# Scales staged in the last bytes of up's weights, x's second batch loaded with the first, scale products one slot later, 24 more warm-up transposes

## The chip, the cores and the metric

One NeuronCore of one Trainium2 chip runs the whole program. The metric is device time in microseconds (us) of one execution. Three executions of the kernel before took 1244.17, 1242.5 and 1244.18 us, median 1244.17. TensorE is the matrix engine (PE in the profile, with its weight loads as PEld), VectorE is DVE, ScalarE is ACT, GpSimd is POOL, and SyncE (SP) issues nearly all transfers; SPq is its queue of DMA issues.

## The reference, cut to what matters

The input x is 128 samples x 32 positions x 512 features. Two blocks are added to it.

Block 0: for each sample, position h has its own state-space kernel of 512 taps, made from the parameters `log_dt`, `C`, `log_A_real`, `A_imag` and `D` (exponentials, sines and cosines); the 512 features are convolved causally with it, masked by the sample's length, and go through a 512x512 base matrix plus a soft mixture of eight rank-16 adapters with thresholded gates. The result is added to x and gives x1.

Block 1: x1 goes through a 512x512 matrix plus the sample's own rank-16 adapter, and then through a gated feed-forward net of width 1792:

```
w_eff = w * (su @ sv)            # for gate, up and down, rank 4
d = silu(x @ gate_eff.T) * (x @ up_eff.T)
out = x1 + d @ down_eff.T
```

So each of the weights gate, up and down (up and gate 1792x512) is first multiplied, element by element, with a rank-4 product `su @ sv` of "scales".

## The kernel before, in words

Everything is float32 made of two reduced parts ("high" by a ScalarE copy, "low" by a VectorE subtraction), and three TensorE products per block of a matrix product (`split3`).

The first stage ("slots", some 290 us) does block 0 and, in its gaps, prepares block 1's weights. It has 32 slots s, one for each position h. All engines run their own list of work in a written order, tied by semaphores:

- TensorE (L1681 on): `conv(s)`, 12 matmuls of the Toeplitz tile `toep` with the split x `ut_r`; then `mixture(s-6)`, `lora_and_gates(s-1)`, each fourth slot a transposition; in the slots of `GU_SLOTS` four small matmuls that make the scales of one pair of gate's or up's blocks, in the slots of `DN_SLOTS` two for down; then `base(s-4)`, 12 matmuls.
- VectorE (L1301 on): the low half of x for the next slot (`u_low(s+1)`), the mask on the convolution's result (`mask_y`), `make_x1(s-6)`, `y_low(s)`, `add_low_part`, the gates each fourth slot, and in the slots of `GU_SLOTS` and `DN_SLOTS` the products weight times scale (L1274, L1279).
- ScalarE (L829 on): `u_high(s+1)`, `y_high(s)`, small copies; in slot 0 also the high part of the base matrix (L844).
- GpSimd (L672 on): four sums and differences of blocks of each scaled weight, then from L699 32 gathers of adapter rows (L689), one after another.
- SP (L524 on): in iteration s it waits until `conv(s)` has ended and loads `toep(s+2)` from DRAM, then stores scaled blocks (of the slot before) and combinations (of two slots before), stores and loads chunks of down (`store_down`, `load_down`), and at s = 9, 13, ... stores a finished batch of x1 (`store_x1`) and loads a batch of x (`load_x`, L440). A batch is four positions, 1 MB, in one of three slots of `xa`. Batch b is first read by `u_high(4b)`, in slot 4b-1. The chunks of down go through four places of `dstage`; chunk c+4 is loaded into the place of chunk c, two slots after c was scaled.

Before the slots stands a start: VectorE and ScalarE make phases, sines and decays of the kernels of positions 0 to 15; `kernels(0)` (L1596) turns them into the kernels' values in PSUM; `kernel_high(0)` and `kernel_low(0)` split them, SP stores them to DRAM (L470) and reads them back as `toep(0)` and `toep(1)` (L474). TensorE fills the time with transposes of the identity (`keep_busy`, L1592): 26 before `kernels(0)`, 64 after. ScalarE's order there is: phase products, high part of the scales (L767, L768), high parts of two weights (L771, L772), `u_high(0)`, `u_high(1)`, `kernel_high(0)`. VectorE's order is: `kernel_low(0)`, phases of positions 16 to 31, `u_low(0)`, `u_low(1)`, two low parts, and the low part of all scales (L1180), which raises `s_tsp`.

The raw scales lie at bytes 65536 to 78848, in the second and third slots of `xa`; so SP waits for `s_tsp` (L480) before it loads x's batches 1 and 2. Gate and up lie at 0 and 28672, seven pairs of 4096 bytes each; pairs 0 to 3 are loaded at the start, pairs 4 to 6 in iterations 9 and 11. The row `dpad` (the parameter D, used by `kernels`) lies in pair 4 of up's place.

After the slots, four groups of samples go through block 1: unit stage, products, down. TensorE is busy there nearly all the time, and the change has no line in it.

Of the kernel before, what the change touches and what calls it, by code (L numbers as in the profile page):

```python
# [6 lines left out]
F32 = mybir.dt.float32  # L7
# [62 lines left out]

GU_SLOTS = (1, 2, 3, 5, 6, 7, 9, 10, 11, 13, 14, 15, 17, 18)
DN_SLOTS = (22, 23, 25, 26, 29, 30, 31)
NGU = 2 * PAIRS
# [23 lines left out]
def build(nc, t):  # L97
    ctx = ExitStack()
    with ctx:
# [3 lines left out]
        def place(name, shape, dt, offset):  # L103

            with ExitStack() as st:
                if offset:
                    st.enter_context(nc.sbuf_tensor(f"below_{name}", [P, offset // 4], F32))
                return st.enter_context(nc.sbuf_tensor(name, shape, dt))
# [23 lines left out]

        scales_raw = place("scales_raw", [P, SC_ALL], F32, 65536)
        scales_h = place("scales_h", [P, SC_ALL], F32R, 78848)
        base_raw = place("base_raw", [P, KD, DIM], F32, 150848)
# [48 lines left out]
        em1 = place("em1", [P, SEQ], F32, 27008)  # L184
        dpad = place("dpad", [1, SEQ * LC], F32, 45056)
        k_r = [k_r0, place("k_r1", [LA, 2, HQ, LC], F32R, 53248)]
# [240 lines left out]
        def _(sp):  # L427
# [3 lines left out]
            sp.dma_start(ident[:], t["ident"]).then_inc(s_cst, 16)  # L431
            sp.dma_start(dpad[:], t["d_row"]).then_inc(s_cst, 16)
            sp.dma_start(len_i[:], t["lengths"].partition_broadcast(P)).then_inc(s_cst, 16)
# [12 lines left out]
            load_x(0)  # L446
            sp.dma_start(base_raw[:], t["base_wt"].rearrange("(k p) n -> p k n", p=P)).then_inc(s_w0, 16)
            sp.dma_start(bias1[:], t["bias1_cols"]).then_inc(s_b1, 16)
            sp.dma_start(blockmask[:], t["blockmask"]).then_inc(s_b1, 16)
# [3 lines left out]

            def load_gate_up(pr):
                for m, name in enumerate(("gate_wt", "up_wt")):
                    sp.dma_start(gu[m][:, pr], t[name].rearrange("(k p) (r i) -> p r k i", p=P, r=PAIRS)[:, pr]
                                 ).then_inc(s_big[pr], 16)

            for pr in range(FIRST_PAIRS):
                load_gate_up(pr)  # L460

# [17 lines left out]
            load_toep(1)  # L479
            sp.wait_ge(s_tsp, 1)  # L480
            for b in range(1, XSLOTS):
                load_x(b)

# [40 lines left out]
            for s in range(SEQ + 6):  # L524
                if s < SEQ - 2:
                    sp.wait_ge(conv_done, s + 1)
                    load_toep(s + 2)
                if s == K_SLOT + 1:
                    store_kernels(1)
                    sp.wait_ge(s_k, 2)  # L530
                    load_gate_up(FIRST_PAIRS)
# [197 lines left out]
        def _(act):  # L729
# [25 lines left out]
            def kernel_high(j):  # L755
# [8 lines left out]
            products(theta_l, ph_l, 1)  # L764
            act.wait_ge(s_scl, 16)
            act.wait_ge(s_cst, 16 * 7)
            act.activation(scales_h[:, 0:SHORT], scales_raw[:, 0:SHORT], ACT.Copy, scale=pick[:, 1:2])  # L767
            act.activation(scales_h[:, SHORT:SC_ALL], scales_raw[:, SHORT:SC_ALL], ACT.Copy, scale=pick[:, 3:4]  # L768
                           ).then_inc(s_thi, 1)
            act.wait_ge(s_w0, 48)  # L770
# [54 lines left out]
            u_high(1)  # L825
            kernel_high(0)
            sines(1)
            decays(1)
# [196 lines left out]
        def _(dve):  # L1025
# [129 lines left out]
            phases_begun(1)  # L1155
            dve.wait_ge(s_cst, 16 * 7)
            step(dve.tensor_copy(len_f[:], len_i[:]))
# [19 lines left out]

            dve.wait_ge(s_thi, 1)
            for n0, n1, n in ((0, SHORT, 0), (SHORT, SC_ALL, 2)):
                last = dve.scalar_tensor_tensor(scales_r[:, n0:n1], scales_raw[:, n0:n1], pick[:, n:n + 1],  # L1180
                                                scales_h[:, n0:n1].bitcast(F32), ALU.mult, ALU.add)
            last.then_inc(s_tsp, 1)

# [117 lines left out]
            for s in range(SEQ):  # L1301
# [19 lines left out]
                if s == K_SLOT:  # L1321
                    kernel_low(1)
                if s == 3:
                    row_indices()
# [256 lines left out]
        def _(pe):  # L1581
# [10 lines left out]
            def keep_busy(n):  # L1592
                for _ in range(n):
                    pe.transpose(sc[0][:, 0:P], ident[:], ident[:])

            def kernels(j):  # L1596
                pe.wait_ge(s_fac, j + 1)
                if j:
                    pe.wait_ge(hwt_done, 1)
                pe.matmul(ps_k[j][0:LA, :], ident[0:1, 0:LA], dpad[:, j * DIM:(j + 1) * DIM], start=True, stop=False)  # L1600
                for h in range(HQ):
                    last = pe.matmul(ps_k[j][0:LA, h * LC:(h + 1) * LC], pfac[j][:, h, :], decay[j][:, h, LA:NDEC],
                                     start=False, stop=h == HQ - 1)
                last.then_inc(s_k, 1)

            pe.wait_ge(s_cst, 16 * 7)
            pe.wait_ge(s_sin, 1)
            keep_busy(26)
            kernels(0)
            keep_busy(64)  # L1610

# [69 lines left out]
            for s in range(SEQ):  # L1681
# [5 lines left out]
                if s >= HB and s % HB == 1:  # L1687
                    transpose_h(s // HB - 1)
                if s == 1:
                    pe.wait_ge(s_tsp, 1)  # L1690
# [240 lines left out]
```

## Time and profile before

| what | value |
|---|---|
| median of three executions | 1244.17 us |
| the profiled execution | 1244.55 us |
| its span, first to last instruction | 1242.7 us |
| TensorE busy | 1183.0 us, 95% of the span |
| VectorE busy | 926.6 us, 75% |
| ScalarE busy | 524.5 us, 42% |
| GpSimd busy | 193.0 us, 16% |
| mean granted TensorE clock | 0.991 |
| chain that ended last | PE 75%, DVE 13%, ACT 5%, DMA 4% |
| moved by DMA | 219.41 MB, mean 177 GB/s |

The chain that ended last is followed back from the last instruction to what released each step. In the page's picture of 40 slices of 31 us, TensorE is busy 3, 6, 8 and 9 tenths in the first four slices and 9 in nearly all that follow, and the granted clock is 9, 8, 9, 9 tenths in the first four; the DMA engines are at 8 tenths there. The DMA part of the chain (4%) belongs for the most part to one line, the loads of x.

### The profile page before, as it was taken

What the parts mean: (1) busy time and instruction counts of PE and PEld (TensorE: products, weight loads), DVE (VectorE), ACT (ScalarE), POOL (GpSimd) and SP (SyncE); (2) the same over time, 40 slices, a digit from 0 to 9 for tenths busy, and PEclk for the clock granted to TensorE, in tenths of its full rate; (3) what the DMA queues carried; (4) which work ended last, traced back from release to release, by engine and by line L of the source; (5) the groups of instructions that cost most, each with busy time, mean ns of one, the idle gap of its engine ahead of it and who ended that gap; (6) DMA issues with size and microseconds to landing.
All of it is one profiled execution on the core that took longest, in us unless ns stands there. A gap on an engine that the chain in (4) does not pass through costs nothing.

```text
span 1242.7 us, 15540 instructions
## 1 busy us (share of the span) xinstructions
PE 1183.0 (95%) x5676; PEld 991.0 (80%) x5676; DVE 926.6 (75%) x1499; ACT 524.5 (42%) x954; POOL 193.0 (16%) x205
## 2 busy tenths in 40 slices
PE   3689999999989999999999999999999999999998
PEld 2578888887878877888888788878887888888886
DVE  7686665764899999838777896577779938777876
ACT  7422222242644455535334463543435525343443
POOL 0143347100000007300000270000005500000000
PEclk9899999999999999999999999999999999999999
DMA  8558877764277579522333785133348731333663
GB/s 287 177 187 271 292 241 240 255 223 140 87 235 246 191 254 346 194 85 77 108 87 101 254 290 184 35 93 89 98 122 311 231 124 51 89 98 96 209 231 133
DMA packets 120111, 219.41 MB, mean 177 GB/s; under 512 B 11234, under 2 KB 61538, under 8 KB 114275
## 3 DMA queue, kind: packets, MB, share of 16 engines
q1 hardware_dynamic: 114658, 210.02, 51.7%
q0 software_dynamic: 5376, 8.40, 2.1%
q8 instruction: 46, 0.75, 0.3%
q14 instruction: 31, 0.25, 0.1%
HBM read 172.08 MB, written 46.30 MB: 176 GB/s over the span
## 4 chain that ended last, share of the span: by engine, by line
PE 75%; DVE 13%; ACT 5%; DMA 4%; issue 2%; SPq 1%; DVEq 0%; ACTq 0%
PE bank_d L1587 18%; PE bank_c L1587 18%; PE bank_a L1587 17%; PE bank_b L1587 10%; PE ps_base L1587 6%; PE ps_conv L1587 3%; DMA xa<-in_x_t 3%; DVE z_r L1028 2%; ACT z_r L731 1%; PE ps_ag L1632 1%; DVE w_r L1028 1%; DVE act L1434 1%; ACT ph_h L738 1%; DVE act_r L1028 1%; DVE x1t L1216 1%
## 5 line engine op out<-in xcount | busy, mean ns | idle before, releaser
L1587 PE MATMUL bank_d<-z_r,w_r 128*128 128x512 f32 x672 | 163.1, 392 | 3.1 <-DVE u L1508 3.1
L1587 PE MATMUL bank_c<-z_r,w_r 128*128 128x512 f32 x672 | 161.9, 390 | 3.3 <-DVE u L1488 3.2
L1587 PE MATMUL bank_a<-z_r,w_r 128*128 128x512 f32 x672 | 161.5, 389 | 0.0
L1587 PEld LDWEIGHTS bank_d<-z_r,w_r 128*128 128x128 f32 x672 | 127.0, 189 | 30.0 <-issue 3.5
L1587 PEld LDWEIGHTS bank_c<-z_r,w_r 128*128 128x128 f32 x672 | 125.8, 188 | 31.2 <-issue 5.3
L689 POOL DMA_INDIRECT low_raw<-in_lora_a,ia_u x96 | 96.7, 1007 | 330.1 <-DVE bg_r L1028 301.8
L1587 PEld LDWEIGHTS bank_a<-z_r,w_r 128*128 128x128 f32 x672 | 125.9, 188 | 26.0
L1028 DVE TENSOR_TENSOR w_r<-w_r 128x512 fp32r<-128x512 f32 x196 | 131.0, 685 | 0.1
L731 ACT ACTIVATE act_r<-act 128x512 fp32r<-128x512 f32 x140 | 88.2, 631 | 83.5 <-PE bank_c L1587 25.5
L1028 DVE TENSOR_TENSOR act_r<-act,act_r 128x512 fp32r<-128x512 f32 x140 | 97.4, 698 | 20.6 <-ACT act_r L731 20.2
L731 ACT ACTIVATE w_r<-w_r 128x512 fp32r<-128x512 f32 x196 | 110.9, 620 | 3.3 <-DMA w_r<-gate_up_scratch 3.3
L1587 PE MATMUL ps_base<-yt_r,base_r 128*128 128x512 f32 x360 | 92.2, 407 | 5.0 <-DVE x1t L1216 5.0
L983 ACT ACTIVATE u<-u 128x512 f32<-128x512 f32 x28 | 17.7, 633 | 176.9 <-DVE u L1490 176.9
L1028 DVE TENSOR_TENSOR z_r<-z,z_r 128x512 fp32r<-128x512 f32 x48 | 32.2, 691 | 73.2 <-ACT z_r L731 72.4
L1587 PEld LDWEIGHTS ps_base<-yt_r,base_r 128*128 128x128 f32 x360 | 68.2, 194 | 20.7 <-DVE x1t L1216 6.2
L1587 PE MATMUL bank_a<-act_r,wdn 128*128 128x512 f32 x336 | 79.7, 392 | 4.9 <-DVE act_r L1028 4.5
L1587 PE MATMUL bank_b<-z_r,w_r 128*128 128x512 f32 x336 | 80.8, 389 | 0.0
L1587 PEld LDWEIGHTS bank_a<-act_r,wdn 128*128 128x128 f32 x336 | 62.5, 188 | 20.8 <-issue 5.8
L1587 PEld LDWEIGHTS ps_conv<-ut_r,toep 128*128 128x128 f32 x384 | 64.3, 196 | 17.5 <-DVE ut_r L1028 5.7
L1587 PE MATMUL ps_conv<-ut_r,toep 128*128 128x512 f32 (+3 forms) x384 | 68.0, 328 | 10.3 <-DVE ut_r L1028 5.2
L1587 PE MATMUL bank_c<-act_r,wdn 128*128 128x512 f32 x336 | 77.6, 390 | 0.0
L1587 PE MATMUL bank_d<-act_r,wdn 128*128 128x512 f32 x336 | 77.5, 389 | 0.0
(248 smaller groups left out, 1919.1 us busy)
## 6 DMA issues: line engine op xcount, KB each, us to landing
w_r<-gate_up_scratch SPq DMA_DIRECT2D x84, 512.0 KB, 3.8
wdn<-down_split_scratch SPq DMA_DIRECT2D x28, 1024.0 KB, 5.3
wdn<-down_split_scratch SPq DMA_DIRECT2D x28, 768.0 KB, 5.1
toep<-kernel_scratch SPq DMA_DIRECT2D x32, 512.0 KB, 4.4
xa<-in_x_t SPq DMA_DIRECT2D x8, 1024.0 KB, 9.0
x_scratch<-x1t SPq DMA_DIRECT2D x8, 1024.0 KB, 5.9
res<-x_scratch SPq DMA_DIRECT2D x8, 1024.0 KB, 5.7
out_x<-res SPq DMA_DIRECT2D x8, 1024.0 KB, 5.0
```

The costliest lines, as they stand in the source:

```text
L689: pool.indirect_dma_start(dst, None, t["lora_a"], bass.IndirectOffsetOnAxis(ap=ia_u[:, sample:sample + 1], axis=0)).then_inc(a_in[u % 2] i ...
L731: return act.activation(out, in_, ACT.Copy)
L738: last = act.activation(out[:, h], mult[:], ACT.Copy, scale=src[:, h:h + 1])
L983: act.activation(u3[:, 0], u3[:, 0], ACT.Silu).then_inc(silu_done, 1)
L1028: return dve.tensor_tensor(out, whole, high_.bitcast(F32), ALU.subtract)
L1216: dve.tensor_tensor(x1t[:, b % 2, :, o].rearrange("p g (h b) -> p h g b", b=HS), base_bank(n)[:].rearrange("p (h g b) -> p h g b", h=HB, b ...
L1434: dve.tensor_tensor(hidden(g, row, half, p), gate, up, ALU.mult).then_inc(mul_done, 1)
L1587: last = pe.matmul(out, wk[a], xk[b], start=start and n == 0, stop=stop and n == total - 1, skip_group_check=more)
L1632: pe.matmul(ps_ag[:, 0:2 * AGW], yt_r[b % 2][:, 0, k, j], ag_r[:, k].rearrange("p s n -> p (s n)"), start=k == 0, stop=False)
```

## The change

- The raw scales go to 40960 (pairs 3 to 6 of up's place), their high parts to 76800. The x slot of batch 1 is free of them from the start, that of batch 2 not.
- `dpad` becomes two tiles, loaded by two transfers: one transfer more on the semaphore `s_cst`, so its waits ask for 8 instead of 7.
- SP loads x's batch 1 right after the base matrix. Up's pair 3 leaves the start. The wait for `s_tsp` goes into iteration 1, after `toep(3)`, and behind it stand the loads of x's batch 2 and of up's pair 3.
- ScalarE makes the high part of the scales after `kernel_high(0)`. VectorE makes the first half of their low part where it made all, and the second half in slot 0 after `y_low(0)`.
- `GU_SLOTS`: slot 1 goes out, slot 19 comes in. The n-th product takes the n-th slot of the list, so each of the 14 moves on by one listed slot. `DN_SLOTS`: 22 goes out, 27 comes in, with the same rule. What hangs on `DN_SLOTS[0]` (the first four loads of down, SP) moves from iteration 21 to 22.
- The second row of warm-up transposes has 88 instead of 64.

```diff
-GU_SLOTS = (1, 2, 3, 5, 6, 7, 9, 10, 11, 13, 14, 15, 17, 18)
-DN_SLOTS = (22, 23, 25, 26, 29, 30, 31)
+GU_SLOTS = (2, 3, 5, 6, 7, 9, 10, 11, 13, 14, 15, 17, 18, 19)
+DN_SLOTS = (23, 25, 26, 27, 29, 30, 31)
...
-        scales_raw = place("scales_raw", [P, SC_ALL], F32, 65536)
-        scales_h = place("scales_h", [P, SC_ALL], F32R, 78848)
+        scales_raw = place("scales_raw", [P, SC_ALL], F32, 40960)
+        scales_h = place("scales_h", [P, SC_ALL], F32R, 76800)
...
-        dpad = place("dpad", [1, SEQ * LC], F32, 45056)
+        dpad = [s4("dpad0", [1, HQ * LC]), place("dpad1", [1, HQ * LC], F32, 54272)]
...
             sp.dma_start(base_raw[:], ...).then_inc(s_w0, 16)
+            load_x(1)
...
             for pr in range(FIRST_PAIRS):
-                load_gate_up(pr)
+                load_gate_up(pr, (0, 1) if pr < FIRST_PAIRS - 1 else (0,))
...
             load_toep(0)
             load_toep(1)
-            sp.wait_ge(s_tsp, 1)
-            for b in range(1, XSLOTS):
-                load_x(b)
...
                 if s < SEQ - 2:
                     sp.wait_ge(conv_done, s + 1)
                     load_toep(s + 2)
+                if s == 1:
+                    sp.wait_ge(s_tsp, 1)
+                    load_x(2)
+                    load_gate_up(FIRST_PAIRS - 1, (1,))
...
             products(theta_l, ph_l, 1)
-            act.wait_ge(s_scl, 16)
-            act.wait_ge(s_cst, 16 * 7)
-            act.activation(scales_h[:, 0:SHORT], ...)
-            act.activation(scales_h[:, SHORT:SC_ALL], ...).then_inc(s_thi, 1)
...
             kernel_high(0)
+            act.wait_ge(s_scl, 16)
+            act.wait_ge(s_cst, 16 * 8)
+            act.activation(scales_h[:, 0:SHORT], ...)
+            act.activation(scales_h[:, SHORT:SC_ALL], ...).then_inc(s_thi, 1)
...
-            dve.wait_ge(s_thi, 1)
-            for n0, n1, n in ((0, SHORT, 0), (SHORT, SC_ALL, 2)):
-                last = dve.scalar_tensor_tensor(scales_r[:, n0:n1], ...)
-            last.then_inc(s_tsp, 1)
+            def scales_low(n):
+                n0, n1 = ((0, SHORT), (SHORT, SC_ALL))[n]
+                dve.wait_ge(s_thi, 1)
+                last = dve.scalar_tensor_tensor(scales_r[:, n0:n1], ...)
+                if n:
+                    last.then_inc(s_tsp, 1)
+            scales_low(0)
...
                 if s == K_SLOT:
                     kernel_low(1)
+                if s == 0:
+                    scales_low(1)
...
             kernels(0)
-            keep_busy(64)
+            keep_busy(88)
...
-                if s == 1:
+                if s == GU_SLOTS[0]:
                     pe.wait_ge(s_tsp, 1)
```

## Rows read from the trace of the kernel before

**Rows 1.** Chain that ended last, 0 to 300 us: start, length, what it was.
```profile
40.52 3.41 PE ps_conv L1587 x12
...
108.95 10.11 DMA xa<-in_x_t
...
192.40 11.92 DMA xa<-in_x_t
...
221.78 11.57 DMA xa<-in_x_t
```

**Rows 2.** Timeline of all engines, start: start, length, instruction, idle before.
```profile
27.67 1.78 ACT L767 ACTIVATE scales_h<-scales_raw,pick 128x1792 fp32r<-128x1792 f32 x1
...
28.37 7.21 PE L1594 MATMUL ps_scale<-ident 128*128 128x128 f32 x64
...
29.35 1.56 ACT L768 ACTIVATE scales_h<-scales_raw,pick 128x1536 fp32r<-128x1536 f32 x1
...
33.54 0.68 DVE L1028 TENSOR_TENSOR k_r<-ps_conv,k_r 16x512 fp32r<-16x512 f32 x1 [3.87 <-ACT k_r L731]
...
36.78 0.89 SPq L474 DMA_DIRECT2D toep<-kernel_scratch  x2
...
40.04 3.81 DVE L1180 SCALAR_TENSOR_TENSOR scales_r<-scales_raw,pick,scales_h 128x1792 fp32r<-128x1792 f32 x2
```

**Rows 3.** Windows: length, busy of PE, PEld, DVE, ACT, POOL; clock, DMA share, GB/s.
```profile
30.00:32.00 2.00, 2.00 (x21) 2.00 (x19) 0.00 (x0) 2.00 (x4) 0.00 (x0) 1.00 0.80 256
42.00:43.00 1.00, 1.00 (x5) 1.00 (x4) 1.00 (x2) 1.00 (x6) 0.00 (x0) 0.50 0.00 0
```

**Rows 4.** DMA issues, 0 to 100 us: KB each, median us from issue to landing.
```profile
kernel_scratch<-k_r SPq DMA_DIRECT2D x2, 32.0 KB, 2.0
kernel_scratch<-zeros SPq DMA_DIRECT2D x1, 31.8 KB, 7.2
```

**Rows 5.** DMA issues from 36 to 43 us: the first two Toeplitz loads.
```profile
toep<-kernel_scratch SPq DMA_DIRECT2D x2, 512.0 KB, 4.2
```

**Rows 6.** DMA issues from 43 to 48 us.
```profile
xa<-in_x_t SPq DMA_DIRECT2D x2, 1024.0 KB, 6.0
toep<-kernel_scratch SPq DMA_DIRECT2D x2, 512.0 KB, 8.3
```

**Rows 7.** Timeline of all engines, slots 0 to 2.
```profile
44.75 12.43 SPq L474 DMA_DIRECT2D toep<-kernel_scratch  x3
...
45.22 1.90 ACT L731 ACTIVATE base_r<-base_raw 128x2048 fp32r<-128x2048 f32 x1
...
53.03 3.75 PE L1587 MATMUL ps_conv<-ut_r,toep 128*128 128x512 f32 x12 [5.25 <-DVE ut_r L1028]
...
56.83 0.69 DVE L1202 TENSOR_TENSOR ym<-ps_conv,mask 128x512 f32<-128x512 f32 x1 [4.47 <-PE ps_conv L1587]
```

**Rows 8.** VectorE's timeline: the last instruction ahead of slot 4's convolution.
```profile
62.43 0.69 DVE L1028 TENSOR_TENSOR ut_r<-xa,ut_r 128x512 fp32r<-128x512 f32 x1
```

**Rows 9.** TensorE's timeline, slots 22, 23, 27 and 28.
```profile
197.75 0.67 PE L1678 MATMUL ps_scale<-scales_r 128*128 128x512 f32 x2
198.25 2.93 PE L1587 MATMUL ps_base<-yt_r,base_r 128*128 128x512 f32 x12
201.02 2.03 PE L1587 MATMUL ps_conv<-ut_r,toep 128*128 128x512 f32 x12
...
206.95 4.61 PE L1587 MATMUL ps_base<-yt_r,base_r 128*128 128x512 f32 x12 [1.73 <-DVE x1t L1216]
...
235.98 3.04 PE L1587 MATMUL ps_base<-yt_r,base_r 128*128 128x512 f32 x12 [0.52 <-DVE x1t L1216]
...
242.43 3.02 PE L1587 MATMUL ps_base<-yt_r,base_r 128*128 128x512 f32 x12
```

**Rows 10.** ScalarE's timeline, slot 23.
```profile
204.34 0.63 ACT L731 ACTIVATE ut_r<-xa 128x512 fp32r<-128x512 f32 x1 [6.11 <-DMA xa<-in_x_t]
```

**Rows 11.** DMA issues from 160 to 170 us: the load of x's batch 5.
```profile
xa<-in_x_t SPq DMA_DIRECT2D x1, 1024.0 KB, 8.6
```

**Rows 12.** SP's timeline, iteration 27.
```profile
235.38 1.19 SPq L502 DMA_DIRECT2D dstage<-in_down_wt  x2
```

**Rows 13.** VectorE's timeline, end of slot 27.
```profile
236.84 0.69 DVE L1028 TENSOR_TENSOR ut_r<-xa,ut_r 128x512 fp32r<-128x512 f32 x1
```

**Rows 14.** DMA issues from 230 to 243 us.
```profile
dstage<-in_down_wt SPq DMA_DIRECT2D x4, 256.0 KB, 4.8
```

More of the change, by code:

```diff
@@ L431, in _ @@
             sp.dma_start(ident[:], t["ident"]).then_inc(s_cst, 16)
-            sp.dma_start(dpad[:], t["d_row"]).then_inc(s_cst, 16)
+            for q in range(2):
+                sp.dma_start(dpad[q][:], t["d_row"][:, q * HQ * LC:(q + 1) * HQ * LC]).then_inc(s_cst, 16)
             sp.dma_start(len_i[:], t["lengths"].partition_broadcast(P)).then_inc(s_cst, 16)
@@ L452, in _, with load_gate_up @@
             sp.dma_start(rowid[:], t["rank_rows"]).then_inc(s_b1, 16)
-            def load_gate_up(pr):
-                for m, name in enumerate(("gate_wt", "up_wt")):
+            def load_gate_up(pr, ms=(0, 1)):
+                for m in ms:
+                    name = ("gate_wt", "up_wt")[m]
                     sp.dma_start(gu[m][:, pr], t[name].rearrange("(k p) (r i) -> p r k i", p=P, r=PAIRS)[:, pr]
@@ L764, in _ @@
             products(theta_l, ph_l, 1)
-            act.wait_ge(s_scl, 16)
-            act.wait_ge(s_cst, 16 * 7)
-            act.activation(scales_h[:, 0:SHORT], scales_raw[:, 0:SHORT], ACT.Copy, scale=pick[:, 1:2])
-            act.activation(scales_h[:, SHORT:SC_ALL], scales_raw[:, SHORT:SC_ALL], ACT.Copy, scale=pick[:, 3:4]
-                           ).then_inc(s_thi, 1)
             act.wait_ge(s_w0, 48)
@@ L826, in _ @@
             kernel_high(0)
+            act.wait_ge(s_scl, 16)
+            act.wait_ge(s_cst, 16 * 8)
+            act.activation(scales_h[:, 0:SHORT], scales_raw[:, 0:SHORT], ACT.Copy, scale=pick[:, 1:2])
+            act.activation(scales_h[:, SHORT:SC_ALL], scales_raw[:, SHORT:SC_ALL], ACT.Copy, scale=pick[:, 3:4]
+                           ).then_inc(s_thi, 1)
             sines(1)
@@ L1155, in _ @@
             phases_begun(1)
-            dve.wait_ge(s_cst, 16 * 7)
+            dve.wait_ge(s_cst, 16 * 8)
             step(dve.tensor_copy(len_f[:], len_i[:]))
@@ L1176, in _ @@
             low(moeb_r[:, 1], moeb_raw[:], moeb_r[:, 0]).then_inc(s_wsp, 1)
-            dve.wait_ge(s_thi, 1)
-            for n0, n1, n in ((0, SHORT, 0), (SHORT, SC_ALL, 2)):
-                last = dve.scalar_tensor_tensor(scales_r[:, n0:n1], scales_raw[:, n0:n1], pick[:, n:n + 1],
+            def scales_low(n):
+                n0, n1 = ((0, SHORT), (SHORT, SC_ALL))[n]
+                dve.wait_ge(s_thi, 1)
+                last = dve.scalar_tensor_tensor(scales_r[:, n0:n1], scales_raw[:, n0:n1], pick[:, 2 * n:2 * n + 1],
                                                 scales_h[:, n0:n1].bitcast(F32), ALU.mult, ALU.add)
-            last.then_inc(s_tsp, 1)
+                if n:
+                    last.then_inc(s_tsp, 1)
+            scales_low(0)
             def row_indices():
@@ L1599, in kernels @@
                     pe.wait_ge(hwt_done, 1)
-                pe.matmul(ps_k[j][0:LA, :], ident[0:1, 0:LA], dpad[:, j * DIM:(j + 1) * DIM], start=True, stop=False)
+                pe.matmul(ps_k[j][0:LA, :], ident[0:1, 0:LA], dpad[j][:], start=True, stop=False)
                 for h in range(HQ):
@@ L1604, in kernels @@
                 last.then_inc(s_k, 1)
-            pe.wait_ge(s_cst, 16 * 7)
+            pe.wait_ge(s_cst, 16 * 8)
             pe.wait_ge(s_sin, 1)
```

## The prediction

> **What bounds the kernel now.** I read the page's shares first: TensorE is busy 95% of the span, and the slices where it isn't full are the first ones. So only the first 290 us can give anything, and the chain of waits over that stretch says where. Its long pieces that aren't TensorE's are loads of x: 10.1, 11.9 and 11.6 us [rows 1]. They are batches 3, 6 and 7, read in slots 11, 23 and 27. A load of batches 1 and 2 isn't in the chain, but it is there in another form: `conv(2)` starts at 53.03 after 5.25 us of idle TensorE [rows 7], and the VectorE instruction named as releaser had ended some time before. The Toeplitz tile of slot 2 was issued at 44.75 [rows 7] and took 8.3 us to land, against 4.2 us for the first two [rows 5, 6]: 44.75 + 8.3 = 53.05. Right ahead of it in SP's queue stood the two loads of x, 2 MB, held back until all the scales' low parts were made (40.04 + 3.81 = 43.85 [rows 2]). That is the first thing bounded. The second is the start: `kernel_low(0)` starts at 33.54 after VectorE idled 3.87 us for ScalarE [rows 2], and ScalarE had been on the scales from 27.67 to 30.8 [rows 2].
>
> **The start, up to `conv(0)`.** The two scale activations leave ScalarE's path: from 27.67 to about 30.85 (29.35 + 1.56 less the overlap), 3.15 us [rows 2]. `kernel_high(0)` and `kernel_low(0)` come 3.15 us earlier: the latter ends at 33.54 + 0.68 - 3.15 = 31.07. Nothing else is late there: `kernels(0)` is done by 28.4, when the transposes start [rows 2]. SP can issue the stores at 31.1; before, they were issued 34.25 and took 2.0 us [rows 4]. But now the queue isn't empty. The DMA engines had work until about 31.7 (share 0.80 in 30 to 32 [rows 3]). The change adds x's batch 1 (1 MB) and takes out up's pair 3 (0.5 MB); a net 0.52 MB at the 0.35 MB/us that the stretch before ran at (4.2 us for 1 MB of toep and 6.0 us for 2 MB of x say 0.25 to 0.35 [rows 5, 6]) is 1.5 us, so the queue drains at 33.2. The zeros, 32 KB, took 7.2 us to land behind the weights [rows 4], which shows that small transfers wait their turn. Stores in at 34.5, toep issued then, landing 3.7 us later (36.78 to 40.5 [rows 1, 2]): 38.2. The transposes: 64 in 7.21 us are 0.113 us each [rows 2], 88 end at 28.37 + 9.9 = 38.3. Both agree, so `conv(0)` starts at C = 38.3 instead of 40.52: 2.2 us.
>
> The Trainium skill ("DMA: Bandwidth & Descriptors", section "Queues, rings and completion order") says that the semaphore increment of a transfer lands only after every earlier write of that DMA engine, so the kernels' small stores can't be seen as done before x and the gate weights ahead of them. By this rule the extra 0.5 MB takes back 1.3 of the 3.15 us; without it the stores would be in at 33.1 and the transposes alone would hold `conv(0)` at 38.3, the same time.
>
> The cover of the 24 transposes: TensorE would be idle there. If toep lands before 38.3 they cost, at most the 2.7 us that they last; at C = 38.3 nothing. What they give: the granted clock fell to 0.50 while `conv(0)` ran (42 to 43 [rows 3]) after TensorE had idled from 35.6 to 40.5, and `conv(0)` took 3.41 us [rows 1] against 2.03 warm [rows 9]. Without the idle I take it warm: 1.4 us. `conv(0)` ends at 40.35 instead of 43.93.
>
> **Slots 0 to 2.** After `conv(0)` the way to `conv(2)` has two branches. By the engines: `mask_y(0)` 0.69, `y_high(0)` 0.63, the base matrix's high part 1.90 [rows 7], `u_high(2)` 0.63, `u_low(2)` 0.69 [rows 8, 10], with handoffs 4.5 us: 44.9. By the queue: toep(2) is issued at 40.4 with nothing ahead of it and takes 4.2 us: 44.6. So `conv(2)` starts at 44.9, and the 5.25 us of idle shrinks to 1.5. The second half of the scales' low part, 1536 of 3328 columns of 3.81 us [rows 2], is 1.76 us on VectorE between `y_low(0)` and `u_low(2)`, from 42.4 to 44.2: ScalarE is on the base matrix and on `u_high(2)` until 44.2, which hides it. If `u_high(2)` came sooner, up to 1.76 us would show. The first half (2.05 us) ends near 38.9, before `conv(0)` does. ScalarE's scale activations now lie from 30.4 to 33.6, where it waited for VectorE's phases.
>
> From `u_low(2)` to `mask_y(2)` VectorE has `mask_y(1)`, `y_low(1)` (with ScalarE's 0.63 between), a 0.29 addition and `u_low(3)`, but no scale product of slot 1 any more: an estimate of 3.5 us from the start of `u_low(2)` at 44.2, so `mask_y(2)` starts at 47.7; `conv(2)`, warm, has ended at 46.9. If it is cold (3.75 [rows 7]) it ends at 48.7 and a microsecond is lost. Before, `mask_y(2)` started at 56.83 [rows 7]. From there to the end of `u_low(4)`, which lets `conv(4)` go, is 62.43 + 0.69 - 56.83 = 6.3 us [rows 7, 8], VectorE without a gap, and slot 2 has one scale product then and now. So slot 4 starts at 54.0 instead of 63.1: **9.1 us**. The new wait of SP for `s_tsp` (44.2) has toep(4), due at 47.0, queued behind it and behind x's batch 2 and up's pair 3, 1.57 MB: at 6.0 us for 2 MB [rows 6] it lands near 52.5, needed at 54.0. That is the margin. If it fails, slot 4 is late by what is missing, at most the 3 us that x cost toep before.
>
> **Slots 4 to 22.** Nearly all of it is TensorE's own time, shifted. Slot 11 keeps its wait for batch 3: the loads ahead of it, pairs 4, are in the same iterations. Slot 19 gets a scale product that lay in slot 1's idle: 0.50 us (197.75 to 198.25 [rows 9]; four of 256 columns are as many as two of 512). VectorE has 3 us free there. Slot 22 loses its two, 0.50 us less, slot 27 gets them: there TensorE waits 0.52 us for x's batch 7 [rows 9], which hides them. Together 0.
>
> **Slot 23.** SP's first four loads of down (1 MB) stood ahead of x1's store and x's batch 6 in iteration 21; that load took 11.9 us [rows 1], ScalarE waited 6.11 us for it [rows 10], TensorE 1.73 us, and the 12 matmuls after it took 4.61 us instead of 2.93 [rows 9]: 3.4 us in all. Now they stand in iteration 22, behind x, and ahead of x is only one store of combinations, 0.5 MB, as ahead of batch 5, which took 8.6 us [rows 11]. From the landing to TensorE's start it is 2.6 us (204.34 to 206.95), and TensorE wants to start at 205.1 (204.55 + 0.5): batch 6 may land until 202.5. With 8.6 us it lands at 200.3, with the full 11.9 less 0.52 MB (1.5 us) and less 0.7 of issue time at 202.1. Both suffice: **3.4 us**. The ends are 0 and 3.4.
>
> The Trainium skill (same page and section) has a DMA engine take turns between queues packet by packet. The gathers of GpSimd then lie between x's packets, and batch 6 would rather behave like 6 and 7 (11.9 and 11.6) than like 5. By that the landing is the 202.1 above or a little later, and the gain can halve.
>
> **Slot 27.** New wait: chunks 6 and 7 of down are used in slot 27, but their place comes free so that SP loads them in iteration 27 itself. Issued at 235.38 [rows 12], landing 4.8 us later [rows 14] at 240.2; VectorE would be ready at 236.84 [rows 13]. It waits 3.4 us; queued behind are 1.3 us of products, `u_low(29)`, `mask_y(28)`, `make_x1(22)`, 0.69 each, so `make_x1(22)` ends at 243.5. TensorE wants it at 242.43 [rows 9]: **1.05 us lost**. The ends: 0 if the load lands in 3.7 us, and 2.8 more if it takes as long as toep behind x; with the clock falling as in slot 23, 1.7 more.
>
> **The sum.** -9.1 + 0 - 3.4 + 1.05 = -11.45 us. The groups after 290 us are released by TensorE's last products and shift whole. Against the profiled execution (1244.55, span 1242.7 and 1.85 around it) that is 1233.1; the median lies 0.4 lower, so 1232.8.
>
> **The rivals.**
> - *Slot 23 keeps its stall.* The gathers now start a slot later, about 190, and lie wholly over batch 6; it lands after 203.5, the clock falls again. Then -8.1: 1236.1. For it: batches 6 and 7, both among gathers, took 11.6 and more. Against: the 0.5 MB less ahead. Chance 0.2.
> - *The start gives less.* The stores land later than 34.5 or `conv(0)` runs cold: C at 40, 1.7 late, and 1.4 of clock: -8.3, 1235.9. For it: 7.2 us for 32 KB of zeros. Chance 0.12.
> - *Slot 27 costs more*, 4 instead of 1.05, by a slow load and the low clock: 1235.8. Chance 0.1.
> - *Slower.* One mechanism: the loads for slot 27 queue behind x's batch 7 and its x1 store, and VectorE stands there while TensorE runs dry. It costs what the landing exceeds 3.7 us, and passes the 12.5 us of gain from a landing of 16 us on; the longest seen in the stretch is 11.9 [rows 1]. At 18 us it is 1246. Chance 0.03.
> - *The change doesn't do what it says*: slot 2 was bound by something else than toep, and only the 3.6 us of the start and slot 23 remain: -6, 1238.4. Against: 44.75 + 8.3 = 53.05. Chance 0.05.
>
> My forecast has 0.5. The range 1230.3 to 1237.0: the low end has slot 27 free of charge and another stall gone, the high end the first three rivals. A measurement here tells about 0.2% (2.5 us) from no change: faster 0.95, within 0.02, slower 0.03.
>
> **What would show it.** `kernel_low(0)` near 30.4, `conv(0)` near 38.3 in 2.0 us at full clock, toep(2) landing in about 4.2 us, slot 4's convolution near 54. In slot 23 no idle before `base` and 12 matmuls in 2.9 us. In slot 27 VectorE waiting some 3 us for dstage, TensorE about 1 us for x1 in slot 28. I am wrong if `conv(0)` starts after 39.5, or if toep(4) is what `conv(4)` waits for, or if batch 6 still ends a wait of TensorE.

## The result and the profile after

The changed kernel takes 1239.57 us (median of 8 executions, 1234.22 to 1241.54), the kernel before, run beside it on the same chip, 1244.63 us (8 executions, 1242.5 to 1246.41). The ratio is 0.9956, 95% interval 0.9943 to 0.9968: faster, by 0.44% or about 5.5 us (5.1 us between the two medians). The forecast was a gain of 11.45 us. The direction was right and the size was twice what came; the time lies above the range.

The profiled execution took 1238.03 us. The page of the changed kernel: the span, the busy time of each engine with its share and instructions, and the shares of the chain that ended last.

```profile
span 1236.2 us, 15589 instructions
...
PE 1182.7 (96%) x5700; PEld 991.4 (80%) x5700; DVE 925.0 (75%) x1499; ACT 524.6 (42%) x954; POOL 191.9 (16%) x205
...
PE 79%; DVE 13%; DMA 3%; ACT 3%; issue 2%; SPq 1%; DVEq 0%; ACTq 0%
```

TensorE's work is the same; the share of DMA in the chain fell from 4% to 3%. The chain of waits of the changed kernel over the first 300 us (start us, us, engine, tile, line) says which transfers are left in it:

```profile
69.46 3.79 PE ps_base L1598 x12
...
101.77 10.80 DMA xa<-in_x_t
...
217.17 7.93 DMA down_scratch<-dstage
225.12 6.71 DMA dstage<-in_down_wt
234.39 4.61 PE ps_base L1598 x12
```

Of the three loads of x in [rows 1], batch 3 stays (10.8 us now, 10.1 before), batches 6 and 7 are gone, and a load of down with the store ahead of it has come in.

**The start and slots 0 to 2.** The timeline of all engines of the changed kernel (start us, us, engine, line, operation, in brackets the idle time before it and what released it); it answers to [rows 2, 7, 8].

```profile
29.34 10.44 PE L1605 MATMUL ps_scale<-ident 128*128 128x128 f32 x88
30.45 0.68 DVE L1032 TENSOR_TENSOR k_r<-ps_conv,k_r 16x512 fp32r<-16x512 f32 x1 [0.71 <-ACT k_r L735]
31.16 0.85 SPq L473 DMA_DIRECT2D kernel_scratch<-k_r  x2
...
39.53 4.02 PE L1598 MATMUL ps_conv<-ut_r,toep 128*128 128x512 f32 x24
...
46.14 2.12 PE L1598 MATMUL ps_conv<-ut_r,toep 128*128 128x512 f32 x12 [1.16 <-DVE ut_r L1032]
48.80 0.69 DVE L1211 TENSOR_TENSOR ym<-ps_conv,mask 128x512 f32<-128x512 f32 x1
54.40 0.69 DVE L1032 TENSOR_TENSOR ut_r<-xa,ut_r 128x512 fp32r<-128x512 f32 x1
```

The low part of the kernels ends at 31.13 (forecast 31.07), the stores are issued at once. `conv(0)` starts at 39.53 instead of 38.3, at the pace forecast (24 matmuls, `conv(0)` and `conv(1)`, in 4.02 us). That is past the 39.5 which the prediction named as a sign of being wrong. From there the forecast holds by the tenth: `conv(2)` 6.6 us later with 1.16 us of idle time where there were 5.25 [rows 7], released by `u_low(2)` and no more by toep; `mask_y(2)` at 48.80; `u_low(4)` ends at 55.09 and `conv(4)` starts at 55.14, 8.03 us earlier than before, against 9.1 forecast.

**Slots 23 and 28.** TensorE's timeline of the changed kernel; it answers to [rows 9].

```profile
197.28 0.67 PE L1689 MATMUL ps_scale<-scales_r 128*128 128x512 f32 x2
197.78 2.93 PE L1598 MATMUL ps_base<-yt_r,base_r 128*128 128x512 f32 x12
...
227.75 2.04 PE L1598 MATMUL ps_conv<-ut_r,toep 128*128 128x512 f32 x12
229.63 0.91 PE L1598 MATMUL ps_base<-hwt_r,moeb_r 128*128 128x512 f32 x3
...
234.39 4.61 PE L1598 MATMUL ps_base<-yt_r,base_r 128*128 128x512 f32 x12 [2.95 <-DVE x1t L1225]
```

In slot 23 there is no idle time and the 12 matmuls take 2.93 us instead of 4.61. In slot 28 a new stall stands, with idle time of 2.95 us and the slow pace after it. What VectorE waited for, from its timeline and SP's, which answer to [rows 12, 13]:

```profile
224.44 1.42 SPq L502 DMA_DIRECT2D dstage<-in_down_wt  x2
...
225.04 0.29 DVE L1233 TENSOR_TENSOR ag_sum<-ag_sum,ps_ag 128x138 f32<-128x138 f32 x1
...
231.24 1.29 DVE L1288 TENSOR_TENSOR dstage<-dstage,ps_scale 128x512 f32<-128x512 f32 x2 [5.91 <-DMA dstage<-in_down_wt]
```

The load was issued when forecast, and VectorE stood 5.91 us instead of 3.4. (The chain above has the store ahead of it landing at 225.10, and the second of the two loads going out then.)

**Three profiles, one table.** A single profile turned out not to be enough, so the changed kernel was profiled three times ("second" and "third" are experiments below). The table reads TensorE's timeline at the start of convolutions; a gain is the start in the profile before less the start in this one, and the rows are the differences between two such points.

| stretch | forecast | first | second | third |
|---|---|---|---|---|
| up to `conv(4)` | +9.1 | +8.03 | +7.90 | +7.95 |
| `conv(4)` to `conv(6)` | 0 | -1.57 | -1.60 | -1.60 |
| `conv(6)` to `conv(14)` | 0 | +0.78 | -1.74 | -1.59 |
| `conv(14)` to `conv(23)` | 0 | +0.03 | -0.16 | -0.06 |
| `conv(23)` to `conv(24)` | +3.4 | +3.58 | +3.57 | +3.39 |
| `conv(24)` to `conv(28)` | 0 | +0.26 | +0.28 | +0.28 |
| `conv(28)` to `conv(29)` | -1.05 | -4.63 | -1.26 | -3.84 |
| gain at `conv(31)` | 11.45 | 6.44 | 6.99 | 4.52 |

The mean gain at `conv(31)` is 6.0 us, near the 5.5 us of the ratio. What comes after `conv(31)` took 983.4 us before and 983.4 and 983.9 in the first and the third, so the shift arrives nearly whole at the end there; the second took 990.3 (told below). In the other seven profiles with the new start it took 985.3 to 986.9 us, so that a gain at `conv(31)` isn't yet a gain in time.

### The profile page after: what moved, and what is told of

Same layout as the page of the kernel before. It is cut to its first block, busy times and chain, and to the rows that moved or that the text cites. A ratio compares the mean times of both kernels' runs of the same rounds, so it can differ in the third digit from the quotient of the medians.

```text
span 1236.2 us, 15589 instructions
## 1 busy us (share of the span) xinstructions
PE 1182.7 (96%) x5700; PEld 991.4 (80%) x5700; DVE 925.0 (75%) x1499; ACT 524.6 (42%) x954; POOL 191.9 (16%) x205
## 4 chain that ended last, share of the span: by engine, by line
PE 79%; DVE 13%; DMA 3%; ACT 3%; issue 2%; SPq 1%; DVEq 0%; ACTq 0%
PE bank_d L1598 19%; PE bank_c L1598 18%; PE bank_a L1598 17%; PE bank_b L1598 10%; PE ps_base L1598 7%; PE ps_conv L1598 3%; DVE z_r L1032 2%; PE ps_ag L1643 1%; ACT z_r L735 1%; DMA xa<-in_x_t 1%; PE ps_scale L1605 1%; DVE w_r L1032 1%; DMA down_scratch<-dstage 1%; DVE act_r L1032 1%; DMA w_r<-gate_up_scratch 1%
## 5 line engine op out<-in xcount | busy, mean ns | idle before, releaser
L735 ACT ACTIVATE yt_r<-ym 128x512 fp32r<-128x512 f32 x32 | 20.2, 632 | 126.6 <-DVE ym L1211 126.6
L1598 PEld LDWEIGHTS bank_c<-act_r,wdn 128*128 128x128 f32 x336 | 62.8, 188 | 13.6 <-issue 0.6
```

Of the source, the lines that this page charges most:

```text
L735: return act.activation(out, in_, ACT.Copy)
L1598: last = pe.matmul(out, wk[a], xk[b], start=start and n == 0, stop=stop and n == total - 1, skip_group_check=more)
```

## The experiments

**The changed kernel again, and a third time.** No edit; for how far one execution's profile can be trusted.

> The changed kernel once more, for a second profile. Its first profile gains 8.0 us up to conv(4), loses 1.5 us in slot 5 where 12 matmuls ran in 3.99 us at a low clock, gains 3.6 us in slot 23 and loses 4.6 us in slot 28. Theory A (the loss in slot 28 is built into the order, that in slot 5 is the clock's and differs between executions): slot 28 loses 4 to 5 us again, slot 5 may be free of it; time 1234 to 1241. Rival B (both are built in): both appear again with the same sizes.

> The changed kernel a third time. Theory A (its loss against the forecast lies in three places: transposes at a low clock, slot 5's clock, slots 11 and 28): conv(31) 6 to 8 us earlier than in the kernel before; slot 28 loses 1.2 to 4.6 us, slot 11 0 to 2.5 us against the profile of before. Rival B: it comes near the forecast's 11 us at conv(31).

Measured: 1239.4 us, ratio 0.9951 (0.9934 to 0.9968), and 1239.84 us, 0.9955 (0.9939 to 0.9971). The terms are in the table. The stall of slot 28 is there each time and costs 1.3 to 4.6 us. The expectation that slot 28 loses 4 to 5 us again missed in the second profile, and the loss in slot 5, expected to come and go, came each time. TensorE's timeline at that place in the second and the third profile:

```profile
235.45 3.01 PE L1598 MATMUL ps_base<-yt_r,base_r 128*128 128x512 f32 x12 [1.16 <-DVE x1t L1225]
```

```profile
236.31 4.61 PE L1598 MATMUL ps_base<-yt_r,base_r 128*128 128x512 f32 x12 [2.14 <-DVE x1t L1225]
```

With 1.16 us of idle time the clock held (3.01 us), with 2.14 it did not (4.61): the stall is the excess of the landing, and in two of the three profiles 1.6 us of clock on top of it.

**Down's scale products in slots 24 and 26 instead of 25 and 26** (slot 27 kept). It frees a place of `dstage` a slot earlier, and the load used in slot 27 goes out earlier.

```diff
-DN_SLOTS = (23, 25, 26, 27, 29, 30, 31)
+DN_SLOTS = (23, 24, 26, 27, 29, 30, 31)
```

> The changed kernel with chunks 2 and 3 of down scaled in slot 24 instead of 25, so that chunks 6 and 7, used in slot 27, are loaded one iteration earlier. Theory A (slot 28's loss is the load issued in the same slot that uses it): VectorE's 5.9 us wait for dstage goes, the 12 matmuls in slot 28 run in 2.9 us, 4 us less than the changed kernel, about 1235.5; slot 24 or 25 may lose up to 0.5 us for VectorE's 1.3 us more beside the gates. Rival B (the queue behind x's batch 7 is what is full, whatever is loaded): a wait of the same size for the new load or for x comes in slots 26 to 28, time as the changed kernel's 1239.6.

Measured: 1238.89 us, 0.9948 (0.9931 to 0.9964). TensorE's and VectorE's timelines of this kernel, slots 27 and 28:

```profile
228.43 3.03 PE L1598 MATMUL ps_base<-yt_r,base_r 128*128 128x512 f32 x12 [0.24 <-DVE x1t L1225]
...
234.87 3.02 PE L1598 MATMUL ps_base<-yt_r,base_r 128*128 128x512 f32 x12
```

```profile
229.30 1.28 DVE L1288 TENSOR_TENSOR dstage<-dstage,ps_scale 128x512 f32<-128x512 f32 x2
```

Neither VectorE nor TensorE waits in slot 28, and `conv(28)` to `conv(29)` loses nothing instead of 1.3 to 4.6 us. The price is 0.34 us in slot 24 and 0.23 us in slot 27, where the changed kernel gained 0.3 (`conv(24)` to `conv(28)`: -0.63 instead of +0.27). So that the stall came from the late place of `dstage` is shown. The time is 0.5 us below the changed kernel's of the run beside it, within the intervals: by the times alone the rest of the gain isn't seen.

**78 transposes instead of 88.**

```diff
-            keep_busy(88)
+            keep_busy(78)
```

> The changed kernel with 78 instead of 88 transposes in the second row. Theory A (in the profile the 88 end at 39.8 and the Toeplitz tile landed at 38.6, so the transposes hold conv(0)): conv(0) starts near 38.7, 1.0 us less in all, about 1238.5. Rival B (the transposes only fill idle time, toep ends the wait): conv(0) stays at 39.5, no difference, or a loss of up to 1.4 us if the clock falls before it.

Measured: 1241.01 us, 0.9962 (0.9948 to 0.9975): no gain. TensorE's timeline:

```profile
28.42 8.73 PE L1605 MATMUL ps_scale<-ident 128*128 128x128 f32 x78
...
39.44 5.57 PE L1598 MATMUL ps_conv<-ut_r,toep 128*128 128x512 f32 x24 [2.29 <-issue]
```

The transposes end at 37.15, but toep lands at 39.4 in this execution, so `conv(0)` starts where it did, and after 2.29 us of idle time its 24 matmuls take 5.57 us instead of 4.02. Because toep was late here, the run doesn't say what fewer transposes give when toep is early. What the cover of the transposes is worth isn't shown either: in the next kernel 2.34 us of idle time at the same place were followed by 24 matmuls in 4.02 us.

**The two lists alone**, in the kernel before. The start and the loads of x are the old ones.

```diff
-GU_SLOTS = (1, 2, 3, 5, 6, 7, 9, 10, 11, 13, 14, 15, 17, 18)
-DN_SLOTS = (22, 23, 25, 26, 29, 30, 31)
+GU_SLOTS = (2, 3, 5, 6, 7, 9, 10, 11, 13, 14, 15, 17, 18, 19)
+DN_SLOTS = (23, 25, 26, 27, 29, 30, 31)
```

> The kernel before with the two lists of slots of the changed one, and nothing else. Theory A (the lists give 3.6 us in slot 23, cost 4.6 in slot 28 and 0.4 in slot 19, and slot 22 gives 0.4; the start is bound by toep and doesn't notice): 0.5 to 1.5 us slower than before, 1245.5. Rival B (the lists are a gain by themselves, the loss in slot 28 comes from the new start): 3 us faster than before, 1241.5.

Measured: 1245.34 us, 0.9994 (0.9981 to 1.0007), against 1245.81 of the kernel before, run beside it: no change. TensorE's timeline:

```profile
52.98 3.75 PE L1587 MATMUL ps_conv<-ut_r,toep 128*128 128x512 f32 x12 [5.89 <-DMA toep<-kernel_scratch]
...
77.56 4.74 PE L1587 MATMUL ps_base<-yt_r,base_r 128*128 128x512 f32 x12
...
243.30 3.04 PE L1587 MATMUL ps_base<-yt_r,base_r 128*128 128x512 f32 x12 [1.45 <-DVE x1t L1216]
```

Slot 23 gives 3.58 us (from -3.01 to +0.57), slot 28 takes 1.59 back, and the rest is lost between `conv(4)` and `conv(6)`: the 12 matmuls at 77.56 take 4.74 us where the profile before shows 2.91. So with the old start too, the clock may fall there. Ahead of `conv(0)`, not shown, it idled 2.34 us and kept its clock. The first line shows slot 2 still waiting for toep, named by the profile this time.

**The new start with the old lists**, the reverse.

```diff
-GU_SLOTS = (2, 3, 5, 6, 7, 9, 10, 11, 13, 14, 15, 17, 18, 19)
-DN_SLOTS = (23, 25, 26, 27, 29, 30, 31)
+GU_SLOTS = (1, 2, 3, 5, 6, 7, 9, 10, 11, 13, 14, 15, 17, 18)
+DN_SLOTS = (22, 23, 25, 26, 29, 30, 31)
```

> The changed kernel with both lists of slots as before: new start alone. Theory A (the parts add up): the scale product of slot 1 is back on VectorE's path, so conv(4) comes 6.5 to 7 us earlier than before instead of 8; slot 23 has its stall of 3.4 us again, slot 28 loses nothing; conv(31) 6 us earlier than in the kernel before, the time 6 us less. Rival B (the lists are needed for the start's gain): no more than 3 us less than before.

Measured: 1238.26 us, 0.9946 (0.9929 to 0.9963), the same as the changed kernel. So the new lists give nothing in the time, with either start. `conv(4)` starts at 57.33, a gain of 5.84, slots 5 and 28 lose nothing, and `conv(31)` comes 10.09 us sooner than before. TensorE's timeline in slot 23:

```profile
198.97 3.00 PE L1598 MATMUL ps_base<-yt_r,base_r 128*128 128x512 f32 x12 [1.54 <-DVE x1t L1225]
```

The stall is there, but at 1.54 us of idle time the clock held, and the slot still gained 1.79 us on the profile before, where it was 1.73 us [rows 9]. Half of the 3.4 us that I had counted for slot 23 is the clock, and in this profile it held after 0.2 us less of waiting.

**Only the order of two loads**, in the kernel before: batches 1 and 2 of x behind toep(2) instead of ahead of it.

```diff
             load_toep(0)
             load_toep(1)
-            sp.wait_ge(s_tsp, 1)
-            for b in range(1, XSLOTS):
-                load_x(b)
...
                     load_toep(s + 2)
+                if s == 0:
+                    sp.wait_ge(s_tsp, 1)
+                    for b in range(1, XSLOTS):
+                        load_x(b)
```

> The kernel before with the loads of x's batches 1 and 2 moved behind toep(2), in iteration 0, and nothing else. Theory A (toep(2) waited in the queue behind 2 MB of x, and that is the 5.2 us idle before conv(2)): toep(2) lands 4.2 us after its issue, conv(2) starts at u_low(2)'s end, 48.4 to 49; toep(3) now stands behind the 2 MB, lands near 53 and takes 1 to 2 us back; conv(4) 2.5 to 4 us earlier, time 3 us less. Rival B (the same bytes must be moved, so the wait only moves from toep(2) to toep(3) or to x): conv(4) within 1 us of 63.2.

Measured: 1241.39 us, 0.9964 (0.9954 to 0.9974), against 1245.88. The DMA issues of this kernel from 44 to 46 us and, below, from 46 to 50 us (count, KB each, us from issue to landing), and TensorE's timeline:

```profile
toep<-kernel_scratch SPq DMA_DIRECT2D x1, 512.0 KB, 4.4
...
toep<-kernel_scratch SPq DMA_DIRECT2D x1, 512.0 KB, 8.9
```

```profile
49.18 2.13 PE L1587 MATMUL ps_conv<-ut_r,toep 128*128 128x512 f32 x12 [0.63 <-DVE ut_r L1028]
...
55.57 3.75 PE L1587 MATMUL ps_conv<-ut_r,toep 128*128 128x512 f32 x12 [2.44 <-issue]
```

toep(2) lands in 4.4 us instead of 8.3 and `conv(2)` comes 3.85 us sooner, released by `u_low(2)`: what bound slot 2 is shown. Now toep(3) stands behind the 2 MB (8.9 us) and TensorE idles 2.44 us ahead of `conv(3)`. Even so, two loads moved by one place give 4.5 us by the medians (3.2 to 5.7 by the interval). The one profile shows less: 2.53 us at `conv(31)`.

**Batch 3 of x ahead of pair 4**, in the changed kernel: the load of gate's and up's pair 4 moves from iteration 9 to 10, behind the load of batch 3.

```diff
                 if s == K_SLOT + 1:
                     store_kernels(1)
+                if s == K_SLOT + 2:
                     sp.wait_ge(s_k, 2)
                     load_gate_up(FIRST_PAIRS)
```

> The changed kernel with pair 4 of gate and up loaded in iteration 10 instead of 9, behind x's batch 3. Theory A (batch 3 is late in slot 11 because 1 MB of weights stands ahead of it): no wait of TensorE in slot 11 and its 12 matmuls at 2.9 us instead of 4.6 to 5.5; 3.5 to 5 us less than the changed kernel, about 1235. Rival B (the batch lands late for the x1 store and the stores of weights around it): slot 11 keeps half of its loss, at most 2 us less.

Measured: 1236.46 us, 0.9925 (0.9908 to 0.9943). TensorE's timeline, slots 11 and 15:

```profile
112.69 2.91 PE L1599 MATMUL ps_base<-yt_r,base_r 128*128 128x512 f32 x12
...
142.42 4.61 PE L1599 MATMUL ps_base<-yt_r,base_r 128*128 128x512 f32 x12 [2.37 <-DVE x1t L1226]
```

Slot 11 gives 3.74 us and shows no wait. In slot 15, that is read next from a fresh batch, 4.22 us are lost: batch 4 took 9.3 us to land behind a store of combinations of 6.9 us. The stall moved by one batch, for a part.

**Both edits: pair 4 later and down's slot 24**, run twice, and once more with 33 instead of 26 transposes ahead of `kernels(0)`.

```diff
+                if s == K_SLOT + 2:
...
+DN_SLOTS = (23, 24, 26, 27, 29, 30, 31)
...
-            keep_busy(26)
+            keep_busy(33)
```

(The last two lines belong to the third run alone.)

> The changed kernel with pair 4 loaded in iteration 10 and chunks 2 and 3 of down scaled in slot 24: slots 11 and 28 both free of their waits. Theory A (the two losses are separate and add): conv(31) 11.5 to 12 us earlier than in the kernel before, time 5 us less than the changed kernel, about 1234. Rival B (a freed stall is given back at the next load): less than 2 us below the better of the two single edits.

> The kernel of the sixth experiment once more. Theory A: conv(31) 10.5 to 12.5 us earlier than in the kernel before whatever the clock does in the start (38.4 to 41.2 for conv(0)), time near 1235. Rival B (its first profile was a lucky one): conv(31) less than 9 us earlier, time near 1238.

> The kernel of the sixth experiment (pair 4 in iteration 10, chunks 2 and 3 in slot 24) with 33 instead of 26 transposes in the first row, which fill the 1.4 us in which TensorE waits for the factors before kernels(0). So far, in six of ten profiles the clock fell between 26 and 34 us and the 88 transposes that follow took 10.3 to 11.9 us, in the others 9.8. Theory A (the fall comes from that idle): full clock from 22 to 40 us, conv(0) at 38.3 to 39, conv(4) near 54.0; up to 1 us less in the median than without. Rival B (the fall has nothing to do with it): the clock falls as before, and if the first row ends late, conv(0) is later by up to 1 us.

Measured: 1234.48 us, 0.9911 (0.9895 to 0.9928); again 1234.91 us, 0.992 (0.9897 to 0.9942); with 33 transposes 1235.16 us, 0.9916 (0.9898 to 0.9934). This is the fastest version, 5 us below the changed kernel. The gain at `conv(31)` is 12.40, 12.55 and 11.33 us, that of the whole span 10.4, 9.6 and 8.8. Between them, right after the slots, lies a row of 18 matmuls (`bank_a<-xt_r,at_r`) that took 2.60 us before and 3.9 to 4.0 in these three. In slot 27 TensorE idles 0.9 to 1.1 us for x1. TensorE's timeline of the first of them:

```profile
28.43 9.83 PE L1606 MATMUL ps_scale<-ident 128*128 128x128 f32 x88
...
140.98 3.02 PE L1599 MATMUL ps_base<-yt_r,base_r 128*128 128x512 f32 x12 [1.14 <-DVE x1t L1226]
```

Here the 88 transposes take 9.83 us (forecast 9.9) and `conv(4)` starts at 54.00, the forecast to the digit; in slot 15 the same wait is 1.14 us long and the clock holds. And of the one with 33 first transposes:

```profile
28.39 9.83 PE L1606 MATMUL ps_scale<-ident 128*128 128x128 f32 x88
...
39.78 4.02 PE L1599 MATMUL ps_conv<-ut_r,toep 128*128 128x512 f32 x24 [1.56 <-issue]
```

The transposes are fast and `conv(0)` is no earlier, because toep, issued at 35.99, landed at 39.7 (38.3 and 38.7 in the two without). Both have to be early, the transposes and toep. Whether more first transposes keep the clock up isn't shown, since in the two without it held as well.

## Why the prediction was right and wrong

**Right: what bound slot 2.** Working back from toep's issue and landing, and not from the releaser that the profile named, gave 3.7 to 4.4 us once the 2 MB stand elsewhere; the reordering alone shows it. The way from `conv(0)` to `conv(4)` was forecast at 15.7 us and took 15.61. The second half of the scales' low part showed in no wait beyond the 1.16 us ahead of `conv(2)`, and toep(4) held up nothing.

**Wrong by 1.1 us: the start.** The step "88 end at 28.37 + 9.9" took the pace of the transposes from one profile. They began at 29.34 by the timeline's grouping and ended at 39.78. The windows of the changed kernel and of the version above (us, busy time and count of PE, PEld, DVE, ACT, POOL, granted clock, DMA share, GB/s):

```profile
28.00:30.00 2.00, 2.00 (x30) 1.91 (x28) 1.67 (x8) 2.00 (x5) 0.00 (x0) 0.50 1.10 348
30.00:32.00 2.00, 2.00 (x18) 2.00 (x17) 1.55 (x2) 2.00 (x2) 0.00 (x0) 0.84 1.08 339
```

```profile
28.00:30.00 2.00, 2.00 (x31) 1.95 (x28) 1.65 (x8) 2.00 (x5) 0.00 (x0) 1.00 1.10 349
```

The granted clock is 0.50 (1.2 GHz) for 2 us and more in the one, 1.00 (2.4 GHz) in the other, with the same program at that place. Of 13 profiles of these kernels, seven show the low clock somewhere between 26 and 34 us, six don't. The profile before is one of the six. The record shows one thing that goes with it: ahead of `kernels(0)` TensorE idled 0.92 to 1.57 us in the seven, and 0.37 to 0.60 or 1.72 to 1.79 us in the six; why is open. In this profile toep, issued at 34.53, was in at 38.2, so here the transposes held `conv(0)`, and not the transfer.

In the other two profiles the step "Stores in at 34.5" missed as well. toep was issued at 35.09 and 35.56 and in at 39.0 and 39.6, and `conv(0)` started at 39.66 and 39.62: in the third, fast transposes would have given next to nothing. SP's timeline of the third:

```profile
31.13 0.85 SPq L473 DMA_DIRECT2D kernel_scratch<-k_r  x2
35.56 8.47 SPq L477 DMA_DIRECT2D toep<-kernel_scratch  x4
```

So my rival for this stretch, stores later than 34.5, came true for up to 1.1 us in two profiles of three, and not in the first; its other half, a cold `conv(0)`, in none.

The DMA issues of the changed kernel, 30 to 43 us, answer to [rows 4, 5]:

```profile
kernel_scratch<-k_r SPq DMA_DIRECT2D x2, 32.0 KB, 2.9
...
toep<-kernel_scratch SPq DMA_DIRECT2D x3, 512.0 KB, 3.7
```

The stores took 2.9 us instead of 2.0, behind the added bytes, and toep 3.7. By the Trainium skill ("DMA: Bandwidth & Descriptors", section "Queues, rings and completion order") the small store's increment lands behind every earlier write of its DMA engine. The traces are in line with it: 2.9, 3.0 and 3.4 us in the three profiles.

**Wrong by 1.6 us: slot 5.** The step "Nearly all of it is TensorE's own time, shifted" missed that this stretch contains a wait after which the clock may fall. TensorE's timeline of the changed kernel and, below, of the kernel before:

```profile
67.81 0.80 PE L1674 MATMUL ps_th<-ident,hw 128*128 128x128 f32 x4 [2.45 <-DVE hw L1267]
...
69.26 3.99 PE L1598 MATMUL ps_base<-yt_r,base_r 128*128 128x512 f32 x12
```

```profile
75.83 0.66 PE L1663 MATMUL ps_th<-ident,hw 128*128 128x128 f32 x4 [2.44 <-DVE hw L1258]
...
76.80 2.91 PE L1587 MATMUL ps_base<-yt_r,base_r 128*128 128x512 f32 x12
```

The wait for `hw` is as long in the profile before (2.44 us) and ended there with 12 matmuls in 2.91 us. Of the eleven profiles in which this wait is 2.42 to 2.45 us long, nine have the low clock behind it (the 12 matmuls take 3.7 to 4.8 us) and two the full one; the two with a shorter wait (1.66 us in the new start with the old lists, 2.36 with down's slot 24) have the full one. The eight of the new start are all low, of the three of the old start one is. By the lists of slots they divide without a rest: the nine with the new lists, the lists alone among them, are low, the two with the old lists are not. That the change itself brings this loss, by its lists rather than by its start, is thus likely and not shown: two profiles with the old lists and such a wait are few, and how a list would do it is open.

**Wrong by 0 to 2.2 us: slot 11.** I named its wait for batch 3 and left it as it was. It lost 0, 2.2 and 1.6 us in the three profiles; slot 13, where the kernel before had idled 0.53 us for x1, gave 0.7 and 0.8 back in the first two, which makes the +0.78, -1.74 and -1.59 of the table. TensorE's idle time in slot 11 was 1.87 us before, and 1.84, 3.28 and 3.44 us in the three profiles, 2.02 and 2.85 us in two kernels with the old start. The load took 10.8, 11.0 and 11.1 us in the three, 10.1 before. It varies by 1.6 us from one execution of the same program to the next, and that batch 3 waits behind pair 4 is shown by the run that moved pair 4.

**Right: slot 23.** 3.4 forecast, 3.39 to 3.58 measured. Batch 6 took 9.7 us and was in at 194.8. By my reckoning of the latest moment, 202.5 less the 7.3 us of shift, it had 0.4 us to spare. ScalarE's timeline of the changed kernel, which answers to [rows 10]:

```profile
194.81 0.63 ACT L735 ACTIVATE ut_r<-xa 128x512 fp32r<-128x512 f32 x1 [3.47 <-DMA xa<-in_x_t]
```

By the same section of the Trainium skill the DMA engines take turns between queues. I had expected the load among gathers to land at 202.1 or later by that, 10.4 us or more after its issue, and with less ahead of it 8.6 us. 9.7 lies between the two, and the stall didn't come. What I didn't see is that about half of this gain was the clock, which in the profile of the new start with the old lists came back without any edit there.

**Wrong by 0.2 to 3.6 us: slot 27.** This is the step that failed by most. The wait of 3.4 us and the "1.05 us lost" stood on 4.8 us for the landing, the median of four loads [rows 14]. The measured landing was 6.8 us in the first profile, about 5.0 and 6.0 in the others. In the first, those 2.0 us are the 1.9 by which TensorE's idle time exceeds the forecast, and the low clock adds the 1.7 that I had named only as an end of the cost. My rival "Slot 27 costs more", with 4 instead of 1.05, had chance 0.1 and was what the first and third profiles show (4.63 and 3.84). The kernel with down's slot 24 shows that this load made the stall. A load whose place comes free in the very iteration of its use has no margin at all: there the term should be the slow end, not the median. With the lists alone the stall cost 1.59, so slot 23's gain and slot 28's loss together gave nothing that the times could tell.

**The rest of the difference.** -1.1 - 1.6 - 0.85 - 2.2, the means over the three profiles of the four terms, are 5.75 us; with +0.3 from slots 24 to 27 that makes the 5.45 between 11.45 and the mean gain of 6.0. So the sum is closed by profiles. The range had failed for the same reason: its high end, 1237.0, took one rival at a time, and here four terms missed at once, two of them put at nothing. Not closed is what part of it belongs to the change: the profile before has the clock at full speed at the start and in slot 5. The record says that it is on the quick side: its mean granted clock is 0.991, and of 41 other executions of that kernel, run beside the experiments, 35 are lower, their median 0.989. Their times have medians of 1245.81, 1245.88 and 1244.53 us, against its 1244.55.

After `conv(31)` one more draw shows. TensorE's timeline of the second profile of the changed kernel, in the first group's down stage:

```profile
494.59 5.96 PE L1598 MATMUL bank_c<-act_r,wdn 128*128 128x512 f32 x18 [4.56 <-DVE act_r L1032]
```

A gather of adapter rows came late; from 460.77, where the first group's down stage begins, to the second group's wait at 576.93 it is 116.16 us there, and 109.7 to 109.8 in the profile before and the two others. A group further on takes 236.2 to 236.3 us in all four.

## What to carry to other kernels

When an edit moves a transfer to the iteration in which its data is used, take its landing at the slow end of the rows and ask at every idle time of TensorE near 1.7 us or above whether the low clock comes on top (here 1.6 us, in all such waits for x1, in most of those for `hw`); and when the forecast is under 1% of the time, profile the kernel before more than once, since the length of each stall varies by a microsecond or two. Ask of every gain at a stall how much of it is the idle time and how much the clock after it. And look at the queue's order first: moving two loads behind a smaller one that is needed earlier gave 4.5 us by the medians, where the whole change gives 5.1, though its one profile shows only 2.5 us at `conv(31)`.

## What the hardware showed

- Ahead of the 12 matmuls of `base`, the idle times for x1 in the 13 profiles fall in two sets. After those up to 1.58 us (0.23 to 1.58, 39 of them) the 12 took 3.00 to 3.06 us. After those from 1.66 us on (1.66 to 3.44, 13 of them) they took 4.30 to 5.49 us. Between 1.58 and 1.66 us of waiting lie 1.6 us of time. Other waits don't divide so: 2.36 us for `hw` was followed by the full clock, 2.44 by either, and ahead of `conv(0)` 2.29 us was followed by the low one and 2.34 by the full one.
- The same program at the same place was granted 1.2 GHz in one execution and 2.4 GHz in another, with transposes running at both: 88 took 9.83 us at the full clock, and 10.31 to 11.94 where it was low for a part.
- The same load of 256 KB in the same iteration landed in 6.8 us in one execution and about 5.0 and 6.0 in two others. The changed kernel's time spreads over 7 us in 8 executions, the kernel's before over 4 to 6 in 8 to 15.
